# Attention and gated feed-forward on eight cores: where the rotated keys are added up

**Profiler page.** The page is one execution under the profiler, slowest core; times in us unless marked ns, Lnnn a source line. Parts: engine busy times, 40 slices in busy tenths (PEclk is TensorE's granted clock), DMA queues, the critical chain, the costliest instruction groups (busy, mean ns, idle before and its releaser), DMA issues.

```text
span 960.5 us, 22497 instructions; the slowest of 8 cores (956.5 to 960.5 us)
## 1 busy us (share of the span) xinstructions
PE 874.8 (91%) x8302; PEld 383.1 (40%) x8440; DVE 601.6 (63%) x785; ACT 496.2 (52%) x658; POOL 238.3 (25%) x293
## 2 busy tenths in 40 slices
PE   5889999989999999999999989999999899998884
PEld 2444444433333333333333334444444444443331
DVE  6663365797887988888898935234432533257656
ACT  2554334534333333323323247777778777867771
POOL 1120200325434344334434321111210421021003
PEclk9999999999999999999999999999999999999998
DMA  8992810002112122121212210120202513035554
GB/s 223 245 206 44 126 18 2 1 2 39 28 28 41 23 38 31 28 39 23 45 23 34 33 24 3 34 35 2 35 3 35 78 25 56 2 78 178 149 148 156
DMA packets 39449, 56.61 MB, mean 59 GB/s; under 512 B 3248, under 2 KB 23728, under 8 KB 39344
## 3 DMA queue, kind: packets, MB, share of 16 engines
q0 software_dynamic: 18192, 27.62, 19.4%
q1 hardware_dynamic: 21152, 27.55, 9.7%
HBM read 74.39 MB, written 8.39 MB: 86 GB/s over the span
## 4 chain that ended last, share of the span: by engine, by line
PE 68%; DVE 12%; issue 8%; ACT 5%; POOL 3%; DMA 2%; DVEq 0%; ACTq 0%; POOLq 0%; SPq 0%
PE PS L814 68%; DVE mp L1171 3%; DMA hbuf<-x 2%; DVE mp L1181 2%; ACT pT L1425 1%; DVE LY L1240 1%; DVE Dc L1252 1%; POOL LY L781 1%; POOL Dc L781 1%; ACT Dc L1408 1%; DVE hbuf L1284 1%; DVE hbuf L1295 1%; ACT pT L1461 1%; ACT xnT L1425 1%; ACT xnT L1372 0%
## 5 line engine op out<-in xcount | busy, mean ns | idle before, releaser
L814 PE MATMUL PS<-xnT,ring 128*128 128x512 bf16 x1490 | 349.7, 380 | 9.5 <-ACT pT L1461 4.1
L1171 DVE TENSOR_REDUCE mp<-PS 128x8 bf16<-128x1024 f32 x240 | 281.4, 1218 | 57.9 <-PE PS L814 57.0
L814 PEld LDWEIGHTS PS<-xnT,ring 128*128 128x128 bf16 x1536 | 139.7, 98 | 183.4 <-issue 32.2
L1425 ACT ACTIVATE pT<-PS 128x1024 bf16<-128x1024 f32 (+1 forms) x192 | 180.1, 992 | 36.3 <-PE PS L814 35.7
L814 PE MATMUL PS<-hbuf,ring 128*128 128x512 bf16 x706 | 174.2, 381 | 13.6 <-issue 10.5
L759 POOL TENSOR_TENSOR hbuf<-pT 128x512 bf16<-128x512 bf16 x84 | 96.5, 1149 | 191.0 <-ACT pT L1461 191.0
L1458 ACT ACTIVATE pT<-PS 128x512 bf16<-128x512 f32 x96 | 57.4, 598 | 127.5 <-PE PS L814 121.1
L1461 ACT ACTIVATE pT<-PS 128x512 bf16<-128x512 f32 x96 | 57.4, 598 | 127.4 <-PE PS L814 127.2
L814 PEld LDWEIGHTS PS<-hbuf,ring 128*128 128x128 bf16 x768 | 65.5, 98 | 89.7 <-issue 29.0
L814 PE MATMUL PS<-qT,kT 32*128 32x256 bf16 (+2 forms) x1267 | 83.8, 277 | 16.2 <-DVE hbuf L1284 6.7
L1252 DVE COPY Dc<-PS 128x512 f32<-128x512 f32 x32 | 22.1, 692 | 115.8 <-PE PS L814 115.3
(11 more groups left out here) (98 smaller groups left out, 799.0 us busy)
## 6 DMA issues: line engine op xcount, KB each, us to landing
hbuf<-xT SPq DMA_DIRECT2D x32, 256.0 KB, 6.7
out<-hbuf SPq DMA_DIRECT2D x32, 256.0 KB, 3.4
ring<-wg POOLq DMA_DIRECT2D x24, 256.0 KB, 3.8
ring<-wu POOLq DMA_DIRECT2D x24, 256.0 KB, 3.8
hbuf<-wqkv POOLq DMA_DIRECT2D x24, 256.0 KB, 13.2
ring<-wd POOLq DMA_DIRECT2D x24, 256.0 KB, 4.9
hbuf<-x SPq DMA_DIRECT2D x8, 512.0 KB, 12.4
vS<-x SPq DMA_DIRECT2D x8, 512.0 KB, 19.7
```

Source lines behind the costliest of these rows:

```text
L814: return pe.matmul(out, lhsT, rhs, start=start, stop=stop, skip_group_check=True)
L1171: ve.tensor_reduce(block_max[:, 2 * hp:2 * hp + 2, at:at + 4], pair(k).rearrange("p (h b k) -> p h b k", h=2, b=4), AX.X, ALU.max).then_in ...
L1425: sc.activation(probs(n)[:, hp * 1024:(hp + 1) * 1024].rearrange("p (h q) -> p h q", h=2)[:, :, 0:N], PS[:, b * 512:(b + 2) * 512].rearran ...
```

**Old kernel.**

| what | value |
|---|---|
| time, median of 3 runs | 1018.49 us (963.71 to 1027.35) |
| the profiled execution's own time | 962.03 us |
| its span, slowest core | 960.5 us (cores 956.5 to 960.5) |
| TensorE matmul busy | 874.8 us, 91% of the span |
| VectorE busy | 601.6 us, 63% |
| ScalarE busy | 496.2 us, 52% |
| GpSimd busy | 238.3 us, 25% |
| mean granted TensorE clock | 0.993 |
| the 16 reads of the keys by ScalarE | 64.5 to 168.0 us from the start of the span |

**Computes.**

```python
xn = _layernorm(x)                                   # x: (8, 2048, 1024), f32
q, k, v = heads(xn @ c_attn_w.T + c_attn_b)          # 16 heads of 64
q_lat, k_lat, v_lat = q @ q2l_w.T, k @ kv2l_w.T, v @ kv2l_w.T   # (+ biases) latent 32
q_lat = q_lat * cos + _rotate_half(q_lat) * sin
k_lat = k_lat * cos + _rotate_half(k_lat) * sin      # the sum that the change is about
att = softmax(causal((q_lat @ wqk_w.T + wqk_b) @ k_lat.T * 32 ** -0.5))
s = ((att @ v_lat) @ l2o_w.T + l2o_b) @ cproj_w.T + cproj_b
g = silu(down(silu(gate(xn)) * up(xn)))              # hidden width 3072, int weights / 127
out = x + s * g
```

**Change tried.** For the keys, TensorE runs the permutation of the sine half alone. VectorE adds the cosine half from SBUF to it and writes `kT`; ScalarE's read of bank 7 in these units is gone. A new semaphore, `kadd_v`, counts the additions, and the waits on the reads of banks 6 and 7 take the right one of two counters.

```diff
+def by_vector(what):
+    return what not in range(NT) and what[0] == "k"
+
+def reads_of(n):
+    first = READS_67[:n]
+    return (sum(not by_vector(w) for w, _ in first), sum(by_vector(w) for w, _ in first))
+
 def free_67(what):
     n = READ_NO[what]
     before = [m for m in range(n) if READS_67[m][1] == READS_67[n][1]]
-    return before[-1] + 1 if before else 0
+    if not before:
+        return False, 0
+    return by_vector(READS_67[before[-1]][0]), reads_of(before[-1] + 1)[
+        by_vector(READS_67[before[-1]][0])]
...
 TensorE:
+            def wait_67(what):
+                vector, count = free_67(what)
+                if count:
+                    pe.wait_ge(kadd_v if vector else ev_67, count)
...
                 pe.wait_ge(qk_v, 4 * u + 4)
-                if free_67(("k", u)):
-                    pe.wait_ge(ev_67, free_67(("k", u)))
-                mm(bank(7), cst("ident"), kc, True, False)
-                mm(bank(7), cst("perm"), ks, False, True).then_inc(rope_mm, 1)
+                wait_67(("k", u))
+                mm(bank(7), cst("perm"), ks).then_inc(rope_mm, 1)
...
                 if n == 0:
                     pe.wait_ge(qk_v, 64)
-                    pe.wait_ge(ev_67, len(READS_67))
+                    pe.wait_ge(ev_67, reads_of(len(READS_67))[0])
+                    pe.wait_ge(kadd_v, reads_of(len(READS_67))[1])
...
 VectorE:
                 if u >= 2:
                     ve.wait_ge(rope_mm, 2 * (u - 1))
+                    ve.wait_ge(kadd_v, u - 1)
...
+            def add_keys(u):
+                g, ch = UNITS[u]
+                sl = slice(g * T + ch * 512, g * T + (ch + 1) * 512)
+                ve.wait_ge(rope_mm, 2 * u + 2)
+                ve.wait_ge(qk_v, 4 * u + 3)
+                ve.tensor_tensor(kT[:, sl], rot[u % 2][2], bank(7), ALU.add).then_inc(kadd_v, 1)
...
+                elif e[0] == "R":
+                    add_keys(e[1])
...
 ScalarE:
                 sc.activation(qT[:, sl], bank(6), AF.Identity, bias=cfc("wqkb")
                               ).then_inc(ev_67, 1)
-                sc.wait_ge(rope_mm, 2 * u + 2)
-                sc.activation(kT[:, sl], bank(7), AF.Identity).then_inc(ev_67, 1)
```

More of the change, by code:

```diff
@@ L610, in build_nc @@
         ev_67 = sem("ev_67")
+        kadd_v = sem("kadd_v")
         full = [sem("full%d" % b) for b in range(7)]
@@ L646, in chunk_read @@
         def chunk_read(ch):
-            return READ_NO[4 * ch + 3] + 1
+            return reads_of(READ_NO[4 * ch + 3] + 1)[0]
         def last_fold(g):
@@ L859, in rope @@
                 pe.wait_ge(qk_v, 4 * u + 2)
-                pe.wait_ge(ev_67, free_67(("q", u)))
+                wait_67(("q", u))
                 mm(bank(6), cst("wqk1"), qc, True, False)
@@ L863, in rope @@
                 pe.wait_ge(qk_v, 4 * u + 4)
-                if free_67(("k", u)):
-                    pe.wait_ge(ev_67, free_67(("k", u)))
-                mm(bank(7), cst("ident"), kc, True, False)
-                mm(bank(7), cst("perm"), ks, False, True).then_inc(rope_mm, 1)
+                wait_67(("k", u))
+                mm(bank(7), cst("perm"), ks).then_inc(rope_mm, 1)
             def turn(tt):
                 pe.wait_ge(nrm_v, tt + 1)
-                if free_67(tt):
-                    pe.wait_ge(ev_67, free_67(tt))
+                wait_67(tt)
                 out = bank(6 + tt % 2).bitcast(BF16)
```

**Estimate beforehand.** The prediction took TensorE to bound the kernel between about 104 and 167 us: 3.5 us from sixteen matmuls, about 0.5 us at the reads' end, nothing for VectorE's addition, so 1018.5 - 4.0 = 1014.5 us, range 954 to 1024 us.

**Outcome.** Run time stayed within half a per cent, down by 0.39%.

| | before | after |
|---|---|---|
| time, median of 10 runs | 963.11 us | 958.22 us |
| ratio of the times | | 0.9961, 95% interval 0.9946 to 0.9976 |
| profiled execution's own time / span | 962.03 / 960.5 us | 957.27 / 955.7 us |
| median span of the eight cores | 957.95 us | 954.4 us |
| first rope to first burst of maxima, core 0 | 105.3 us | 102.1 us |

The time is 0.39% less, some 3.8 us (interval 2.3 to 5.2). In some executions of either kernel the cores of one die show a lower granted clock (0.81 to 0.83 on four cores in one of 1093.59 us); they are outside the ratio, and so are 1018.49 and 1027.35 us, two of the three runs behind the earlier median. "Rope" is the group of matmuls on banks 6 and 7 of one unit, and the "first burst of maxima" is the first use of `kT`; the last two rows of the table are read from the timelines of core 0, which is the slowest core after.

The account below looks back on a forecast made before the run.

Parts of the forecast that it names:

- The time, 1014.5 us: Whole kernel: likeliest time after the change, 1018.5 - 4.0 us; 958 for the profiled execution's 962.03.
- The difference, -4.0 us: Whole kernel: sum of the predicted gains and costs, -4.0 us or 0.4%.
- The matmuls, 16 x 0.22 = 3.5 us on the path: Each of 16 units' ropes: TensorE loses one matmul of 512 columns, 0.22 us each, 3.5 us in all.
- VectorE's addition costs nothing on the path: Each unit: the addition, estimated at 0.75 us, fits VectorE's 1.65 us idle after the last table product; cost nothing.
- The end of the reads, -0.5 us more: Before the first burst of maxima: VectorE adds beside ScalarE's read of the queries, so about 0.5 us more comes out.
- Given back later, nothing: Rest of the span: little of the gain should be given back, since TensorE is 91% busy.
- ScalarE's 16 reads don't count: ScalarE loses 16 reads of some 0.6 us but doesn't bound, except before the first burst of maxima.
- The strongest way to the other side: Every unit: VectorE stands at the addition, table products slip, TensorE waits; +12.0 - 3.5 us, or 1027 us; slower: chance 0.03.

**Why the prediction was near in its difference and wrong in its time.**

The main cause: TensorE bounds all but the first and the last of the sixteen units in which queries and keys are made, and the change takes one matmul of 512 columns out of each. The stretch that holds their fourteen ropes takes 84.88 us and not 87.90, alike on all eight cores. With that matmul alone taken out of the kernel before, and nothing moved to VectorE, the ratio was 0.9962; with it put back into the changed kernel, 1.0003; the change itself has 0.9961. With four put back in each unit, the 64 matmuls cost 13.65 us between the first rope (the matmuls that put a unit's rotated queries and keys together) and the first burst of maxima (the first use of all keys), 0.213 us each, and 0.216 us each in the fourteen units.

**The time, 1014.5 us: wrong.** The step that failed is the level from which the sum was taken off, "1018.5 - 4.0". The 1018.49 us were the median of three runs of which two lay far above the third (1018.49 and 1027.35 against 963.71 us); over ten runs, seven of them between 960.42 and 963.71, the kernel before took 963.11 us, and after the change it took 958.22. Had the sum been taken from the profiled execution's own 962.03 us, the forecast would have been 958 us, as the prediction wrote in brackets and did not use. The spans (956.5 to 960.5 us) and the granted clock (0.993 to 0.994 on every core) in the profile said which level the rows belonged to. The range, 954 to 1024 us, holds the time only because it was widened to cover both levels.

**The difference, -4.0 us: near in size.** The ratio gives -3.8 us, with 2.3 to 5.2 in its interval. That it comes so near is in part luck: the trace of core 0 has 3.2 us between the first rope and the first burst, and every term of the sum was put too favourably, the matmuls at 3.5 us for 3.1, the end at 0.5 for 0.25, the addition at nothing for some 0.17.

**The matmuls, 16 x 0.22 = 3.5 us on the path: right in mechanism, with 14 of 16 units in full.** On core 0, from the transposes of the fourth input tile after the first rope to the start of the last rope, it was 165.30 - 77.40 = 87.90 us before and 162.12 - 77.24 = 84.88 after: 3.02 us, which is 14 times 0.216. In the first unit the matmul gives 0.07 us on core 0 (15.27 in place of 15.34 us), since ScalarE's and VectorE's work on the last input tiles bounds there; in the last one it gives nothing by itself (2.07 and 2.06 us from the rope to the burst).

**VectorE's addition costs nothing on the path: right in the steady units, wrong in the first.** It was estimated at 0.75 us and took 0.68; it starts right behind VectorE's last product and ends 0.84 us before TensorE's next result, where 0.7 us were forecast. Doubled, it left the unit at 4.57 us. Four additions made the unit 5.29 us and the ratio 1.0122. In the first unit the addition stands ahead of the layer statistics on VectorE, and there it costs 0.17 us on core 0, by a difference no larger than the spread between cores; a second addition costs 0.60 us there and three more 1.8 us, on the cores whose clock stays full. The prediction read its idle time from one steady unit and took it for all sixteen.

**The end of the reads, -0.5 us more: half of it.** The prediction let the burst start as soon as ScalarE had read the queries. The burst waited instead for VectorE's addition, which can't start before the rope's last matmul and ended after ScalarE's read; 2.07 us became 1.82, a gain of 0.25 us.

**Given back later, nothing: borne out within what one trace can tell.** The three parts on core 0, +0.10 in the first unit (-0.07 for the matmul, +0.17 for the addition), -3.02 in the next fourteen and -0.25 in the last, sum to 3.2 us; the eight cores' median span is 3.5 us shorter, and core 0 needs 791.8 us after the first burst where it needed 792.6. On the eight cores it is 790.3 to 792.6 us before and 790.4 to 791.9 after.

**ScalarE's 16 reads don't count: right.** ScalarE's busy time fell by 7.9 us, and the kernel that keeps the reads away but runs the matmul is as slow as the one before.

**The strongest way to the other side, a TensorE that waits for VectorE in every unit: did not come about.** It needs more than two additions in a unit, as the kernels with two and with four additions in each unit showed. With four, TensorE does wait for VectorE in most units, and the fourteen units take 93.01 us and not 84.88.

**What to carry to other kernels.**

Where one engine is busy throughout a stage, its work priced by the step between instructions (0.216 us here, not the 379 ns of a record) is the gain, and what the work is moved to was free here as long as its engine's total in a period stayed below that period: 4.33 to 4.57 us, with room for two additions and not for four. Check the first and the last period apart from the steady ones, as other work stands in line there, and price the parts of a change one by one: the matmul's absence was worth the whole gain, though it can only go when its sum is made elsewhere, and VectorE in place of ScalarE was worth 0.24 us at the end and some -0.17 at the start. Where a difference is of a few microseconds, read it from the same stretch on every core: the time of the slowest core also holds what a single core loses to its clock in one place, some 2.9 us here. Before a sum is taken from a measured time, see that this time and the profile are of the same level.

**What the runs showed of the hardware.**

A run of matmuls of 512 columns is spaced by 0.216 us at a granted clock of 1.00 (16 of them take 3.62 us, the last one recorded with 0.38), and this held for 56 of them added inside a busy stage (12.09 us). The Trainium skill, "TensorE: Matmul & The Clock Gate", section "Back-to-back issue gap", gives 512/2.4 + 2.5 = 216 ns for the isolated gap, and the trace agrees; its 131 ns for a sustained stream is not what this kernel shows, whose stream of weight loads and matmuls stays at 216 ns.

Between 60 and 170 us the granted clock is 1.00 on all eight cores before and after the change, but in the first unit of some kernels a core falls to the lower level of 1.2 GHz behind idle time of TensorE. With four additions in each unit, two cores idled for the same 3.18 us; on one the next 16 matmuls took 3.61 us, on the other 6.48 us at a granted clock of 0.50.

VectorE's addition with an operand in PSUM is recorded with 677 ns, but a second one right behind it starts 0.59 to 0.60 us after the first (159.06 and 159.65 us in the kernel with two additions). So four of them cost a period less than four records. The Trainium skill, "VectorE: DVE Perf Modes", section "The TRN2 errata — SBUF-src ops pay a fixed extra latency per instruction", has 120 cycles plus one for each column at 0.96 GHz for a read from PSUM into SBUF, without a faster mode. For 512 columns that is 658 ns, an estimate; the record is 3% above it.
